# Joining the turned halves ahead of the out product for all groups, with the first join on VectorE

### What does this kernel compute?

```python
xn = _layernorm(x, n1_g, n1_b)
beta = jnp.einsum('btd,kd->btk', xn, in_proj_w)
br, bi = (beta[..., :K], beta[..., K:])
cr, ci = _eigenstate_fft(log_decay, frequency, br, bi)   # c[n] = sum over m of kern[n - m] * beta[m]
...                                                      # coupling of cr and ci
eig = jnp.concatenate([cr, ci], axis=-1)
out = jnp.einsum('btk,dk->btd', eig, out_proj_w)
h = jax.nn.sigmoid(jnp.einsum('btd,ed->bte', xn, gate_w) + gate_b) * out
x = x + h
x2 = _layernorm(x, n2_g, n2_b)
hid = jax.nn.silu(jnp.einsum('btd,md->btm', x2, mlp_w1) + mlp_b1)
x = x + jnp.einsum('btm,dm->btd', hid, mlp_w2) + mlp_b2
```

### What was edited?

`UNJOINED` goes from 2 to 0: groups 0 and 1 now go the way of groups 2 and 3. `turn_back` then makes the sine half by two instructions of 64 partitions each, which swap the upper and lower partitions, in place of one of 128 partitions; `join_turned` subtracts the halves; `out` makes one product per token tile instead of two. The join of group 0 is a new step of VectorE, after `turn_back:0`; that of group 1 is a new step of GpSimd, ahead of `first_factor:0`. On VectorE `first_shift:0` moves ahead of `x_ratio:1`, and `first_shift:1` ahead of `rotate_in:2`. All other steps keep their order.

```diff
-    UNJOINED = 2
+    UNJOINED = 0
...
         VECTOR = in_order("""
...
-            offset_share:0 x_mean:2 low_gate_rows:0 past_dots:0 rotate_in:1 scan:0 turn_back:0 add_swing:1
-            scan:1 x_mean:3 turn_back:1 first_tile:0 first_tile:1 x_ratio:1 first_shift:0 rotate_in:2
-            first_shift:1 first_residual:1 x1_variance:1 low_x1:0 x_ratio:2 x1_mean:1 scan:2 low_wup:2
+            x_mean:2 low_gate_rows:0 past_dots:0 rotate_in:1 scan:0 turn_back:0 join_turned:0 add_swing:1 scan:1
+            x_mean:3 turn_back:1 first_tile:0 first_tile:1 first_shift:0 x_ratio:1 first_shift:1 rotate_in:2
+            first_residual:1 x1_variance:1 low_x1:0 x_ratio:2 x1_mean:1 scan:2 low_wup:2 turn_back:2 rotate_in:3
...
         POOL = in_order("""
...
-            x_factor:2 x_factor:3 x_inner:2 first_factor:0 low_wdown:1 first_factor:1 low_wup:0 low_wup:1
+            x_factor:2 x_factor:3 x_inner:2 join_turned:1 first_factor:0 low_wdown:1 first_factor:1 low_wup:0
```

More of the change, by code:

```diff
@@ L337, in build @@
             split_frequency:0 angles:0 angles:1 x_variance:0 powers:0 cosine:0 norm_first:0 spiral:0
-            chunk_turns:0 x_variance:1 x_ratio:0 turn_by_chunk:0 turn_by_chunk:1 offsets:0 x_mean:1
-            past_stats:0 past_variance:0 past_stats:1 past_variance:1 rotate_in:0 x_variance:2 x_variance:3
-            offset_share:0 x_mean:2 low_gate_rows:0 past_dots:0 rotate_in:1 scan:0 turn_back:0 add_swing:1
-            scan:1 x_mean:3 turn_back:1 first_tile:0 first_tile:1 x_ratio:1 first_shift:0 rotate_in:2
@@ L352, in build @@
-            last_centre:0 last_centre:1 last_finish:0 last_finish:1""")
+            chunk_turns:0 x_variance:1 x_ratio:0 turn_by_chunk:0 turn_by_chunk:1 offsets:0 x_mean:1 past_stats:0
+            past_variance:0 past_stats:1 past_variance:1 rotate_in:0 x_variance:2 x_variance:3 offset_share:0
+            x_mean:2 low_gate_rows:0 past_dots:0 rotate_in:1 scan:0 turn_back:0 join_turned:0 add_swing:1 scan:1
+            x_mean:3 turn_back:1 first_tile:0 first_tile:1 first_shift:0 x_ratio:1 first_shift:1 rotate_in:2
@@ new lines, in build @@
+            first_residual:1 x1_variance:1 low_x1:0 x_ratio:2 x1_mean:1 scan:2 low_wup:2 turn_back:2 rotate_in:3
+            low_hidden:1 halve_offset:0 low_wdown:0 first_residual:2 low_wdown:2 low_x1:1 scan:3 x1_variance:2
+            turn_back:3 low_hidden:4 dequantise:0 x1_mean:2 x_ratio:3 first_residual:3 x1_variance:3
+            dequantise:1 low_x1:2 x1_mean:3 second_residual:0 mlp_offset:1 half_result:0 second_residual:1
+            low_hidden:9 low_ffn:0 low_x1:3 y_mean:0 low_hidden:10 dequantise:2 dequantise:3 half_result:1
@@ new lines, in build @@
+            low_y:0 y_mean:1 low_hidden:13 low_hidden:14 second_residual:2 half_result:2 low_hidden:16 low_ffn:2
+            low_hidden:17 second_residual:3 y_mean:2 rest_of_z:0 low_y:1 half_result:3 low_hidden:19 y_mean:3
+            low_y:2 low_hidden:21 low_hidden:22 rest_of_z:1 rest_of_z:2 result:0 low_y:3 result:1 z_mean:0
+            z_mean:1 low_hidden:28 rest_of_z:3 result:2 low_hidden:30 finish:0 finish:1 low_last:0 z_mean:2
+            last_result:0 last_result:1 last_centre:0 last_centre:1 last_finish:0 last_finish:1""")
@@ L353, in build @@
         POOL = in_order("""
             x_factor:0 x_inner:0 x_factor:1 x_inner:1 past_factor:0 past_factor:1 weight_rows:0 add_swing:0
-            x_factor:2 x_factor:3 x_inner:2 first_factor:0 low_wdown:1 first_factor:1 low_wup:0 low_wup:1
-            low_wup:3 x1_factor:1 add_swing:2 join_turned:2 low_hidden:0 low_hidden:2 x_inner:3 add_swing:3
-            low_hidden:3 low_wdown:3 x1_factor:2 join_turned:3 low_hidden:5 x1_factor:3 mlp_offset:0
-            low_hidden:6 x2_factor:0 low_hidden:7 low_hidden:8 low_ffn:1 x2_factor:1 y_factor:0
@@ new lines, in build @@
+            low_wup:1 low_wup:3 x1_factor:1 add_swing:2 join_turned:2 low_hidden:0 low_hidden:2 x_inner:3
+            add_swing:3 low_hidden:3 low_wdown:3 x1_factor:2 join_turned:3 low_hidden:5 x1_factor:3 mlp_offset:0
+            low_hidden:6 x2_factor:0 low_hidden:7 low_hidden:8 low_ffn:1 x2_factor:1 y_factor:0 low_hidden:11
+            low_hidden:12 y_inner:0 y_factor:1 mlp_offset:2 y_inner:1 low_ffn:3 mlp_offset:3 x2_factor:2
+            low_hidden:15 y_factor:2 x2_factor:3 low_hidden:18 low_hidden:20 y_factor:3 y_inner:2 y_inner:3
@@ L364, in build @@
+            z_factor:0 low_hidden:23 low_hidden:24 low_hidden:25 z_factor:1 low_hidden:26 low_hidden:27
+            low_hidden:29 z_factor:2 finish:2 last_z_factor:0 last_z_factor:1""")
         WARM = 4
```

### What does the profiler show before the change?

How to read it: one execution, slowest core, us unless ns; L and a number is a source line. 1 busy time by engine, 2 the same in 40 slices (tenths; PEclk the granted TensorE clock), 3 DMA queues, 4 the chain that set the end, 5 groups by cost and what they waited for, 6 DMA issues and landing times.

```text
span 142.0 us, 2898 instructions; the slowest of 8 cores (140.5 to 142.0 us)
## 1 busy us (share of the span) xinstructions
PE 132.7 (93%) x1000; PEld 126.0 (89%) x1000; DVE 105.7 (74%) x346; ACT 98.6 (69%) x213; POOL 74.0 (52%) x89
## 2 busy tenths in 40 slices
PE   7959799999999999999999999999999999999950
PEld 4747689888998999998999999998999999999940
DVE  2999698999899799968899507999446706556772
ACT  4176987498899438799498975759856855996510
POOL 3064294029808796389946996414370182805051
PEclk9995999999999999999999999999999999999997
DMA  4699996000007825243000000000000000000422
GB/s 37 222 288 310 339 327 105 0 2 0 0 5 222 252 120 205 95 143 155 5 0 0 0 5 0 0 2 2 5 0 0 0 5 0 0 0 5 147 75 74
DMA packets 3982, 11.18 MB, mean 79 GB/s; under 512 B 576, under 2 KB 1664, under 8 KB 3200
## 3 DMA queue, kind: packets, MB, share of 16 engines
q1 hardware_dynamic: 3824, 10.86, 24.9%
q10 hardware_dynamic: 144, 0.13, 0.3%
HBM read 9.94 MB, written 1.05 MB: 77 GB/s over the span
## 4 chain that ended last, share of the span: by engine, by line
PE 62%; POOL 11%; DVE 8%; issue 7%; ACT 5%; DMA 5%; SPq 1%; POOLq 0%; DVEq 0%; ACTq 0%
PE ps_hid L595 7%; PE ps_hid L596 7%; PE ps_hid L597 7%; PE ps_gate L667 5%; DMA win_raw<-win 5%; POOL hid_lo L568 4%; PE ps_acc L595 4%; PE ps_acc L596 3%; PE ps_acc L597 3%; PE ps_out L686 3%; PE ps_T L622 3%; POOL rows_g L548 3%; PE ps_hid L724 3%; PE ps_beta L656 2%; POOL fdown_lo L539 2%
## 5 line engine op out<-in xcount | busy, mean ns | idle before, releaser
L568 POOL TENSOR_TENSOR hid_lo<-past,hid_hi 128x512 fp32r<-128x512 f32 x18 | 24.2, 1353 | 13.9 <-ACT hid_hi L856 13.9
L1052 ACT ACTIVATE past<-ps_hid,cols_sb 128x256 f32<-128x256 f32 x36 | 15.1, 470 | 10.8 <-PE ps_hid L597 7.3
L595 PE MATMUL ps_hid<-x1T_hi,wup_hi 128*128 128x256 f32 x64 | 18.5, 289 | 0.0
L596 PE MATMUL ps_hid<-x1T_lo,wup_hi 128*128 128x256 f32 x64 | 18.1, 282 | 0.0
L597 PE MATMUL ps_hid<-x1T_hi,wup_lo 128*128 128x256 f32 x64 | 18.0, 282 | 0.0
L595 PE MATMUL ps_hid<-yT_hi,fup_hi 128*128 128x256 f32 x62 | 17.6, 285 | 0.2 <-DVE yT_lo L1316 0.2
L596 PE MATMUL ps_hid<-yT_lo,fup_hi 128*128 128x256 f32 x62 | 17.5, 283 | 0.0
L597 PE MATMUL ps_hid<-yT_hi,fup_lo 128*128 128x256 f32 x62 | 17.4, 281 | 0.0
L1505 DVE TENSOR_TENSOR hid_lo<-ps_hid,hid_hi 128x512 fp32r<-128x512 f32 x13 | 8.9, 688 | 10.1 <-ACT hid_hi L856 10.0
L1052 ACT ACTIVATE ps_hid<-ps_hid,cols_sb 128x256 f32<-128x256 f32 x26 | 10.5, 441 | 7.7 <-PE ps_hid L597 6.2
L595 PEld LDWEIGHTS ps_hid<-x1T_hi,wup_hi 128*128 128x128 f32 x64 | 12.1, 189 | 0.4 <-DVE hid_lo L1505 0.3
(11 more groups left out here) (280 smaller groups left out, 447.5 us busy)
## 6 DMA issues: line engine op xcount, KB each, us to landing
scales<-s SPq DMA_DIRECT2D x2, 1024.0 KB, 7.9
x_in<-x_own SPq DMA_DIRECT2D x4, 256.0 KB, 8.1
past<-x_past SPq DMA_DIRECT2D x2, 512.0 KB, 7.3
wup_raw<-w SPq DMA_DIRECT2D x1, 1024.0 KB, 10.6
wdown_raw<-w SPq DMA_DIRECT2D x1, 1024.0 KB, 13.6
wup_raw<-q SPq DMA_DIRECT2D x1, 1024.0 KB, 8.1
wdown_raw<-q SPq DMA_DIRECT2D x1, 1024.0 KB, 5.9
out<-rows_g SPq DMA_DIRECT2D x3, 256.0 KB, 2.5
```

Source lines behind the costliest of these rows:

```text
L568: nc.gpsimd.tensor_tensor(low, plain, high.bitcast(F32), ALU.subtract).then_inc(low_done, 1)
L595: nc.tensor.matmul(dst, w_hi, a_hi, start=start, stop=False, **kw)
L596: nc.tensor.matmul(dst, w_hi, a_lo, start=False, stop=False, **kw)
L1052: last = nc.scalar.activation(plain[:, h, :], hidden(q, h), ACT.Silu, bias=bias[:, m:m + 1])
```

### How fast was the old version?

| | |
|---|---|
| median of 3 runs | 143.86 us (143.8 to 144.08) |
| the profiled execution's own time | 143.82 us |
| its span, slowest core | 142.0 us (cores 140.5 to 142.0) |
| TensorE matmul busy | 132.7 us (93%) |
| VectorE busy | 105.7 us (74%) |
| ScalarE busy | 98.6 us (69%) |
| GpSimd busy | 74.0 us (52%) |

### What was predicted before the run?

TensorE's gapless chain of waits between 24 and 45 us, fed by a packed VectorE, was taken as the bound. The 1.7 us saved turns into waits and 0.8 us more besides, giving 144.7 us, range 143.5 to 145.5.

### What happened to the run time?

New time over old: 1.0115, so slower.

| | before | changed |
|---|---|---|
| median | 143.83 us (143.69 to 144.08, 4 runs) | 145.51 us (145.0 to 145.76, 4 runs) |
| ratio to before | 1 | 1.0115, 95% interval 1.0085 to 1.0145 |
| profiled execution: its own time, spans of the cores | 143.82 us, 140.5 to 142.0 us | 145.0 us, 142.0 to 143.2 us |
| TensorE matmul busy | 132.7 us | 131.8 us |
| VectorE busy | 105.7 us | 107.0 us |

The change made the kernel 1.68 us slower, or 0.9% to 1.5% by the interval of the ratio. On the chip that ran the first four experiments, some cores' granted TensorE clock fell to about 0.95 in many executions, so the ratios there have wide intervals and aren't used; those four are read from the trace of a core without that loss.

The account below looks back on a forecast made before the run.

Parts of the forecast that it names:

- 1.7 us come off TensorE: Out products of groups 0 and 1: halving both products of 1.73 us takes 1.7 us off TensorE.
- VectorE gets 1.45 us more: VectorE before 30 us: split sine halves add 0.5 us per group, group 0's join 0.42 us, in all about 1.45 us.
- Both out products start late: Out products on TensorE: first starts about 0.5 us late, ends 0.35 us early; second starts about 1.1 us late.
- VectorE's low half of x1 holds the MLP's first product, which starts 0.8 us late: Low half of turned x1 ends at 39.65 or 39.8 us, so the first MLP product moves from 39.00 to 39.8.
- From there on TensorE carries 0.8 us, and no more, to the end: After the first MLP product: the 0.8 us loss stays, as later TensorE has almost no gaps to win it back.
- The way to the other side, an earlier shift that lets half of the saving survive: Path into x1: earlier shift shortens it, VectorE's later work gives way, half the saving survives, 143.0 us; chance of faster 0.17.

Follow-up runs that it names:

- the first four experiments: Changed kernel with full out products, kernel before with short ones, changed kernel in old order, changed kernel with one sine instruction: stretch 20.36, 18.65, 20.16, 19.36 us.

### Why was the prediction right in direction and half in size?

The prediction was 144.7 us, 0.84 us above the kernel before, with a range up to 145.5 us; measured were 145.51 us, 1.68 us above, just past the top of the range.

The main cause of the loss is VectorE. The stretch that matters goes from the first scan (step `scan:0`) to VectorE's low half of the first hidden pair (step `low_hidden:1`). In the kernel before it took 18.87 us, and VectorE was busy for 17.62 of them. The change gave it two split sine halves and a join, and the stretch took 20.30 us. With these and the small reordering taken away, and the out products of groups 0 and 1 kept short (four matmuls each instead of eight), the stretch fell to 18.65 us, and the kernel took 143.62 us beside 143.66 us of the kernel before on the same chip.

**1.7 us come off TensorE.** Right as a count: two products of 1.73 us are halved. What it was worth was measured in both kernels. With the short products put alone into the kernel before, the stretch got 0.22 us shorter; with the full products put back into the changed kernel, it got 0.06 us longer.

**VectorE gets 1.45 us more.** Nearly right: the first residual step moved from 4.09 to 5.61 us after the first scan, 1.52 us. The parts, each taken out of the changed kernel alone: one sine instruction instead of two in both groups gave 0.94 us back, the join of group 0 left out gave 0.33 us, and the old order of the three small steps `first_shift:0`, `x_ratio:1` and `first_shift:1` gave 0.14 us. All three together gave 1.65 us, 0.24 us more than their sum. Half of that is a wait: with one sine instruction VectorE reached the second of the shifts, `first_shift:1`, sooner and waited there 0.42 instead of 0.30 us for GpSimd's factor, a wait that the old order of the steps avoids. The other half is a dependency: the join, which reads the sine half, starts 0.45 us after the one sine instruction (24.75 and 25.20 us on core 1), and where the join is left out too, the step behind starts 0.33 us after it (24.88 and 25.21 us).

**Both out products start late.** Right, but each by 0.3 us or so too little. In the kernel before, on core 1, where the first scan starts at 23.43 us:

```profile
25.37 0.60 PE L686 MATMUL ps_out<-wout_sb,back 128*128 128x256 f32 x2
...
30.36 0.60 PE L686 MATMUL ps_out<-wout_sb,back 128*128 128x256 f32 x2
```

Counted from the first scan, the first product began 0.75 us later than before (0.5 forecast), and TensorE's next product began only 0.05 us earlier (0.35 forecast). The second product began 1.39 us later (1.1 forecast), and the next one 0.63 us later (0.3 forecast).

**VectorE's low half of x1 holds the MLP's first product, which starts 0.8 us late.** The size is right: on core 1 it moved from 13.90 to 14.64 us after the scan, 0.74 us. The way there was partly another. 0.63 us of it had come with TensorE's own out products, and only the last 0.11 us was the wait for VectorE. The product also needs only the first of the low half's two instructions, and it began 0.19 us before the second one ended.

**From there on TensorE carries 0.8 us, and no more, to the end.** This is the term that was too small. VectorE itself was 1.24 us late at the low half of x1, where the hand-off to TensorE had about 0.5 us to spare, and it stayed late. It was in charge again at the third product of the MLP, which waits for the low half of its weights, step `low_wup:2` of VectorE. In the kernel before, on core 1, VectorE's step first and then TensorE's product:

```profile
39.07 0.67 DVE L1190 TENSOR_TENSOR wup_lo<-wup_raw,wup_hi 128x512 fp32r<-128x512 f32 x1
```

```profile
40.21 0.28 PE L595 MATMUL ps_hid<-x1T_hi,wup_hi 128*128 128x256 f32 x1
```

and in the changed kernel:

```profile
40.59 0.67 DVE L1189 TENSOR_TENSOR wup_lo<-wup_raw,wup_hi 128x512 fp32r<-128x512 f32 x1
```

```profile
41.35 0.36 PE L594 MATMUL ps_hid<-x1T_hi,wup_hi 128*128 128x256 f32 x1
```

The step ended 0.47 us ahead of the product before; now it ends 0.09 us ahead, and the product starts 1.06 us later than before, counted from the scan. The fourth product overwrites the bank that VectorE's first hidden pair reads. The rows of the kernel before (core 5), VectorE's step first and then TensorE's:

```profile
43.79 0.69 DVE L1505 TENSOR_TENSOR hid_lo<-ps_hid,hid_hi 128x512 fp32r<-128x512 f32 x1
```

```profile
44.54 0.39 PE L595 MATMUL ps_hid<-x1T_hi,wup_hi 128*128 128x256 f32 x1
```

and of the changed kernel (core 3):

```profile
44.72 0.69 DVE L1504 TENSOR_TENSOR hid_lo<-ps_hid,hid_hi 128x512 fp32r<-128x512 f32 x1
```

```profile
45.47 0.39 PE L594 MATMUL ps_hid<-x1T_hi,wup_hi 128*128 128x256 f32 x1
```

VectorE's step ends at 44.48 and TensorE starts at 44.54; it ends at 45.41 and TensorE starts at 45.47. In both kernels TensorE follows at once, 0.06 us later. So there was no slack at this place before, though the chain of waits named TensorE's own out product as what came ahead. On core 1 the product moved from 19.62 to 21.05 us after the scan, 1.43 us, and that is what arrived: the shortest core's span rose from 140.5 to about 142.0 us. These 1.43 us are VectorE's 1.24 us and most of a wait of 0.23 us for GpSimd's added swing, a wait that the kernel before did not have. The rest up to 1.68 us lies within the interval of the ratio, 1.2 to 2.1 us.

**The way to the other side, an earlier shift that lets half of the saving survive.** It did not happen. The earlier shift made VectorE wait 0.30 us for GpSimd's factor, and the new order cost 0.14 us.

On the price of the split, the Trainium skill, VectorE: DVE Perf Modes, section "Two Vector instructions with no wait between them", says that an instruction whose inputs or output start in another quadrant of partitions than the last ones did starts only when all earlier ones have finished. The traces agree: where the changed kernel's sine half is one instruction of 128 partitions again, it starts 0.34 us after the cosine one (24.54 and 24.88), while in the changed kernel the pair that crosses from one half of the partitions to the other starts 0.43 us after it (25.21 and 25.64), when the 0.42 us of the first are over.

### What carries over to other kernels?

A chain of waits names one engine at each step; where a second engine is packed in the same stretch, a saving on the first can win no more than the second engine's slack. Here 1.73 us of matmuls were worth 0.22 us. Before work is moved from one busy engine to another, lay their timelines side by side and follow the receiver's delay past its first hand-off, to each later one, until a hand-off has more slack than the delay. When cores differ by more than the effect, count from a common event in the trace: here it resolved 0.06 us, where the ratio of the times left 1.5 us open to either side.

### What did the runs show of the hardware?

Half the partitions don't make a VectorE instruction cheaper. A product of 64x256 elements took 0.42 us, as long as one of 128x256, so the split doubled the price. Where instructions of 128 partitions follow each other without a wait, each starts 0.34 us after the last, 0.08 us before that one ends; with the crossing instructions this overlap is lost.

GpSimd took 0.73 us for the join of 128x256 elements, and VectorE 0.42 us.

The fourth scan took 1.87 us on VectorE, the first three 0.75 us each for the same shape, in the kernel before as in the changed one. No run looked into that.
